# Layer 1 of a four-layer network: experts on routed, padded tiles of tokens behind the recurrent scan, with all their products in one gap of each step

### What is the reference?

```python
def step(h, xs):                       # 512 steps, h is 8 x 256
    xzt, xrt, xht = xs                 # x @ W_z, x @ W_r, x @ W
    z = jax.nn.sigmoid(xzt + h @ U_z + vz)
    r = jax.nn.sigmoid(xrt + h @ U_r + vr)
    hh = jnp.tanh(xht + r * h @ U + vh)
    h_new = (1.0 - z) * h + z * hh
    return (h_new, h_new)
...
probs = jax.nn.softmax(xm @ Wg, axis=-1)          # xm: 4096 x 256
topk_p, topk_i = jax.lax.top_k(probs, 2)
...
for e in range(8):                                 # xs: the 8192 (token, expert) rows, sorted by expert
    h = jax.nn.relu(xs @ W1[e] + b1[e])            # 256 -> 512
    ye = h @ W2[e] + b2[e]                         # 512 -> 256
    y = y + (e_sorted == e)[:, None] * ye
out = zeros.at[tok_idx].add(y * p_sorted[:, None])
```

### Which lines change?

The chunk becomes a slot of 64 steps (512 tokens). Each token is sent, by indirect DMA, to two rows of a buffer in DRAM that is sorted by expert and padded to 15 tiles of 128 rows; each tile has one expert. For each tile the kernel gathers that expert's weights by an indirect DMA (128 rows of 2308 float32, three buffers), loads the tile's rows, transposes them, makes 8 products of 128 columns and 4 of 256 columns, and stores the result to DRAM, from where the tokens gather their two rows, weigh them and are transposed back. A table made when the kernel is built spreads this over the steps of the next two slots, with the products only in the gap between the candidate and the new state (`credit` grows at odd positions alone). The loops over chunks become straight code. The bias of the scan becomes a bfloat16 product instead of a float32 one.

```diff
-def layer1(nc, sem, xT, cT, ident, condT, W, U, C, bias, Wg, W1, b1, W2, b2):
+def layer1(nc, sem, xT, ident, condT, W, U, C, bias, Wg, experts, gathers):
...
+    SLOT = 64
+    CHUNK = SLOT * B
+    NCH = T // SLOT
...
+    PAIRS = 2 * CT
+    NTILE = PAIRS + E - 1
+    ROWS = NTILE * P
...
+    FIRST = 2 * 22
+    POS = 2 * SLOT
+    fixed = {1: [("score", 0)], 16: [("rank", 0)]}
+    for t in range(CT):
+        fixed.setdefault(2 * (4 + t) + 1, []).append(("turn", t))
+        fixed.setdefault(2 * (35 + t) + 1, []).append(("back", t))
+    COST = {"score": 4, "rank": 2, "turn": 2, "back": 2, "take": 2, "up": 1, "down": 2}
+    stream = [("take", 0)]
+    for n in range(NTILE):
+        for c in range(HC):
+            stream += [("up", n, c, 0), ("up", n, c, 1)]
+            if c == 1:
+                stream += [("down", n - 1, 2), ("down", n - 1, 3)] if n else []
+                stream += [("take", n + 1)] if n + 1 < NTILE else []
+        stream += [("down", n, 0), ("down", n, 1)]
+    stream += [("down", NTILE - 1, 2), ("down", NTILE - 1, 3)]
+    total = sum(COST[i[0]] for i in stream) + sum(COST[i[0]] for v in fixed.values() for i in v)
+    late = {}
+    credit, done = 0.0, 0
+    for pos in range(FIRST, FIRST + POS):
+        credit += total / SLOT * (0.0 if pos % 2 == 0 else 1.0)
+        credit -= sum(COST[i[0]] for i in fixed.get(pos % POS, ()))
+        while done < len(stream) and (credit >= COST[stream[done][0]] or pos == FIRST + POS - 1):
+            late.setdefault(pos, []).append(stream[done])
+            credit -= COST[stream[done][0]]
+            done += 1
...
+        wbuf = [sb(f"wbuf{j}", [P, WIDTH]) for j in range(3)]
+        rows = [sb(f"rows{j}", [P, D]) for j in range(2)]
+        rowsT, hid, y = sb("rowsT", [P, 2, KC, P]), sb("hid", [P, 2, HC, P]), sb("y", [P, 2, D])
...
+                def load(n):
+                    m = g * NTILE + n
+                    if m >= 2:
+                        sp.wait_ge(turned, m - 1)
+                    sp.dma_start(rows[m % 2][:], xe[g % 2][n * P:(n + 1) * P, :]).then_inc(rows_in[m % 2], 16)
+                sp.wait_ge(sent, (g + 1) * PAIRS * 16)
+                if g >= 2:
+                    sp.wait_ge(got_in, (g - 1) * PAIRS * 16)
+                load(0)
+                load(1)
+                for n in range(NTILE):
+                    m = g * NTILE + n
+                    if n + 2 < NTILE:
+                        load(n + 2)
+                    sp.wait_ge(y_done, m + 1)
+                    sp.dma_start(ye[g % 2][n * P:(n + 1) * P, :], y[:, m % 2]).then_inc(stored[m % 2], 16)
...
+            def weights(m):
+                if not 0 <= m < NCH * NTILE:
+                    return
+                g, n = m // NTILE, m % NTILE
+                pool.wait_ge(tile_known, g + 1)
+                if m >= 3:
+                    pool.wait_ge(y_done, m - 2)
+                carry(pool, passed)
+                nc.gpsimd.indirect_dma_start(
+                    out=wbuf[m % 3][:], out_offset=None, in_=experts,
+                    in_offset=bass.IndirectOffsetOnAxis(ap=w_row[g % 2][:, n:n + 1], axis=0),
+                    bounds_check=E * P - 1, oob_is_err=False).then_inc(w_in[m % 3], 16)
+            def dispatch(g):
+                pool.wait_ge(placed, g + 1)
+                pool.wait_ge(send_ready, g * CT + CT)
+                if g >= 2:
+                    pool.wait_ge(turned, (g - 1) * NTILE)
+                carry(pool, passed)
+                for t in range(CT):
+                    for j in range(2):
+                        nc.gpsimd.indirect_dma_start(
+                            out=xe[g % 2], out_offset=bass.IndirectOffsetOnAxis(ap=goes[g % 2][:, 2 * t + j:2 * t + j + 1],
+                                                                         axis=0),
+                            in_=send[:, t, :], in_offset=None, bounds_check=ROWS - 1,
+                            oob_is_err=False).then_inc(sent, 16)
+            def collect(g):
+                for j in range(2):
+                    pool.wait_ge(stored[j], ((g + 1) * NTILE + 1 - j) // 2 * 16)
+                if g:
+                    pool.wait_ge(back_pre, g * CT)
+                carry(pool, passed)
+                for t in range(CT):
+                    for j in range(2):
+                        nc.gpsimd.indirect_dma_start(
+                            out=got[:, t, j, :], out_offset=None, in_=ye[g % 2],
+                            in_offset=bass.IndirectOffsetOnAxis(ap=goes[g % 2][:, 2 * t + j:2 * t + j + 1], axis=0),
+                            bounds_check=ROWS - 1, oob_is_err=False).then_inc(got_in, 16)
+            for g in range(NCH + 1):
+                m = g * NTILE
+                if g < NCH:
+                    dispatch(g)
+                    for n in range(3):
+                        weights(m + n)
+                if g:
+                    collect(g - 1)
+                if g < NCH:
+                    for n in range(3, NTILE):
+                        weights(m + n)
...
-                    nc.tensor.matmul(out, ident[:], spread(v[:, g, m, :], STEPS),
+                    nc.tensor.matmul(out, v3[:, g, m * P:(m + 1) * P], sel.rearrange("p s b -> p (s b)"),
...
+            def take(g, n):
+                m = g * NTILE + n
+                pe.wait_ge(rows_in[m % 2], m // 2 * 16 + 16)
+                misc_free(g, "take", n)
+                for k in range(KC):
+                    last = nc.tensor.transpose(misc[:, k, :], rows[m % 2][:, k * P:(k + 1) * P], ident[:])
                 last.then_inc(turned, 1)
...
+            def up_product(g, n, c, k):
+                m = g * NTILE + n
+                if k == 0:
+                    if c == 0:
+                        pe.wait_ge(rowsT_ready, m + 1)
+                        pe.wait_ge(w_in[m % 3], m // 3 * 16 + 16)
+                    if m * HC + c >= 2:
+                        pe.wait_ge(hid_ready, m * HC + c - 1)
+                last = nc.tensor.matmul(h_ps[c % 2][:, 0:P], wbuf[m % 3][:, k * H + c * P:k * H + (c + 1) * P],
+                                        rowsT[:, m % 2, k, :], start=(k == 0), stop=(k == KC - 1))
+                if k == KC - 1:
+                    last.then_inc(h_pre, 1)
+            def down_product(g, n, c):
+                m = g * NTILE + n
+                pe.wait_ge(hid_ready, m * HC + c + 1)
+                if c == 0 and m:
+                    pe.wait_ge(y_done, m)
+                last = nc.tensor.matmul(y_ps[:], hid[:, m % 2, c, :],
+                                        wbuf[m % 3][:, AT_W2 + c * D:AT_W2 + (c + 1) * D],
+                                        start=(c == 0), stop=(c == HC - 1))
+                if c == HC - 1:
+                    last.then_inc(y_pre, 1)
...
+            for slot in range(NCH + 2):
+                for s in range(SLOT):
+                    q = slot * SLOT + s
+                    p, at = q // STEPS % 2, q % STEPS * B
+                    if q < T:
                         pe.wait_ge(hi_ready, q + 1)
                         recur(0, p, at, hi)
                         pe.wait_ge(lo_ready, q + 1)
                         recur(0, p, at, lo).then_inc(r_pre, 1)
                         recur(1, p, at, hi)
                         recur(1, p, at, lo).then_inc(z_pre, 1)
-                    if g is not None:
-                        if s == 0:
-                            pe.wait_ge(c_ready, g * 3 + 3)
-                        for n in up_at(s, 1):
-                            up_product(g, n)
-                        for n in down_at(s, 1):
-                            down_product(g, n)
-                    if t0 is not None:
+                    ffn(slot, 2 * s)
+                    if q < T:
                         pe.wait_ge(rh_hi_ready, q + 1)
                         recur(2, p, at, rh_hi)
                         pe.wait_ge(rh_lo_ready, q + 1)
                         recur(2, p, at, rh_lo).then_inc(hh_pre, 1)
-                    if g is not None:
-                        if s == 0:
-                            route(g)
-                        if s == LAG:
-                            turn(g)
-                        for n in up_at(s, 2):
-                            up_product(g, n)
-                        for n in down_at(s, 2):
-                            down_product(g, n)
-                    if t0 is not None:
+                    ffn(slot, 2 * s + 1)
+                    half = q // STEPS + 1
+                    if half < T // STEPS:
                         j = s % STEPS
                         for piece in pieces[j * len(pieces) // STEPS:(j + 1) * len(pieces) // STEPS]:
-                            project(1 - p, (t0 + (p + 1) * STEPS) * B, piece)
-                if g is not None:
-                    finish(g)
...
-            chunk(0, None)
-            pe.wait_ge(f_loaded, 16 * (3 + 2 * E))
-            with hinted_loop(nc, pe, NCH - 1) as i:
-                chunk(i * CSTEPS + CSTEPS, i)
```

(285 more changed lines are left out.)

234 lines of the change are left out of this document (97 added, 137 removed).

### What did one profiled run look like?

One profiled execution on the slowest core, in us unless ns is written; L12 is line 12 of the kernel. 1 busy time (PEld: TensorE's weight loads), 2 busy tenths in 40 slices (PEclk: granted clock), 3 DMA queues, 4 the chain that ended last, 5 costly groups with the idle time before them and its releaser, 6 DMA issues. The chain is left out here.

```text
span 6103.4 us, 212261 instructions
## 1 busy us (share of the span) xinstructions
PE 5187.2 (85%) x86214; PEld 4367.4 (72%) x86214; DVE 2510.2 (41%) x13830; ACT 1628.2 (27%) x9188; POOL 361.9 (6%) x340
## 2 busy tenths in 40 slices
PE   6774689999999999989999825996699999999566
PEld 6773178888888888877878723664588888889233
DVE  1115844444443443423444431222555555555221
ACT  2221322222223222222222100110244444444111
POOL 0000000000000000000000021002100000000154
PEclk9999669999999999997999957997555555555688
DMA  0000020000000000000000012222200000000144
GB/s 33 2 2 15 0 73 2 2 2 2 2 2 2 2 2 2 2 27 2 2 2 2 4 51 69 61 62 75 60 4 4 4 4 4 4 4 4 54 91 75
DMA packets 90102, 125.58 MB, mean 21 GB/s; under 512 B 14812, under 2 KB 76516, under 8 KB 89018
## 3 DMA queue, kind: packets, MB, share of 16 engines
q1 hardware_dynamic: 65704, 77.67, 4.1%
q0 software_dynamic: 18432, 30.03, 2.5%
q10 hardware_dynamic: 5138, 5.25, 0.2%
HBM read 80.81 MB, written 35.66 MB: 19 GB/s over the span
## 5 line engine op out<-in xcount | busy, mean ns | idle before, releaser
L820 PE MATMUL l_ps_h<-c_T,l_w 128*128 (+1 forms) x2048 | 619.8, 429 | 10.2 <-ACT l_hid L932 10.2
L319 PE MATMUL l_ifg<-l_lo,l_wp 128*128 128x8 f16 x12288 | 567.6, 169 | 33.8 <-issue 33.8
L319 PE MATMUL l_ifg<-l_hi,l_wp 128*128 128x8 f16 x12288 | 559.9, 169 | 6.5 <-DVE l_hi L408 4.5
L835 PE MATMUL l_ps_y<-l_w,l_hid 128*128 128x256 f32 x2048 | 562.7, 398 | 0.0
L319 PEld LDWEIGHTS l_ifg<-l_hi,l_wp 128*128 128x128 f16 x12288 | 451.0, 105 | 105.1 <-DVE l_hi L408 105.1
L319 PEld LDWEIGHTS l_ifg<-l_lo,l_wp 128*128 128x128 f16 x12288 | 462.9, 105 | 34.7 <-issue 34.6
L820 PEld LDWEIGHTS l_ps_h<-c_T,l_w 128*128 128x128 f32 x2048 | 380.5, 206 | 47.9 <-ACT l_hid L932 11.7
L362 ACT ACTIVATE l_s_if<-l_ifg 128x16 f32<-128x16 f32 x1024 | 187.4, 183 | 697.7 <-PE l_ifg L319 635.7
L835 PEld LDWEIGHTS l_ps_y<-l_w,l_hid 128*128 128x128 f32 x2048 | 349.9, 189 | 28.4
L397 DVE TENSOR_TENSOR l_fc<-l_s_if,l_cell 128x8 f32<-128x8 f32 x1024 | 171.3, 167 | 390.2 <-ACT l_s_if L362 390.2
L298 PE MATMUL l_ifg<-x_T,l_wx 128*128 (+1 forms) x792 | 303.0, 488 | 21.3 <-DVE l_wx L382 21.3
(11 more groups left out here) (353 smaller groups left out, 11407.0 us busy)
## 6 DMA issues: line engine op xcount, KB each, us to landing
l2e_w<-in_L_ffn_W_dram SPq DMA_DIRECT2D x21, 1024.0 KB, 13.5
l3e_w<-in_L_ffn_w_dram SPq DMA_DIRECT2D x48, 256.0 KB, 3.4
l_w<-in_L_ffn_W_dram SPq DMA_DIRECT2D x16, 512.0 KB
expert_in<-l2r_zeros SPq DMA_DIRECT2D x1, 5124.0 KB
l2e_rows<-expert_in SPq DMA_DIRECT2D x7, 732.0 KB
expert_out<-l2e_y ACTq DMA_DIRECT2D x7, 732.0 KB
x_T<-in_xT_dram SPq DMA_DIRECT2D x1, 4096.0 KB, 12.6
out_dram<-l2c_xn SPq DMA_DIRECT2D x8, 512.0 KB, 3.3
```

The costliest lines, as they stand in the source:

```text
L319: last = nc.tensor.matmul(sums(p, g, m)[:, at:at + B], wp[:, part, k, cols(g, m)], state[j][:, k], start=False, stop=True, skip_group_chec ...
L820: last = nc.tensor.matmul(h_ps[n % 2][:], w1[:, e, k, c * P:(c + 1) * P], cT[:, k, bass.ds(g * CHUNK, CHUNK)], start=(k == 0), stop=(k == ...
L835: last = nc.tensor.matmul(y_ps[t][:, 0, :], hid[:, e % DEPTH, c, t * P:(t + 1) * P], w2[:, e, c, :], start=(c == 0), stop=(c == HC - 1))
```

### How long did it take before?

| | |
|---|---|
| median of 3 runs (lowest, highest) | 6105.12 us (6095.8, 6125.65) |
| the profiled execution: time, span | 6105.19 us, 6103.4 us |
| TensorE busy, share of the span | 5187.2 us, 85% |
| VectorE, ScalarE, GpSimd busy | 2510.2, 1628.2, 361.9 us |
| products of layer 1's experts, L820 and L835 | 2048 each, mean 429 and 398 ns |
| DMA moved | 125.58 MB, mean 21 GB/s |

### What happened to the run time?

The kernel now needs 1.2% more time.

| | before | after |
|---|---|---|
| median (lowest, highest) | 6100.65 us (6095.8, 6125.65) | 6176.14 us (6162.65, 6191.68) |
| ratio | | 1.0116, 95% interval 1.0079 to 1.0153 |
| layer 1, from its first load to the first of layer 2 | 770.7 to 2721.0, 1950 us | 768.4 to 2823.6, 2055 us |
| all 512 steps of its scan | 1854 us, 3.63 us a step | 1875 us, 3.67 us a step |

The change made the kernel 1.2% slower. Layer 1 alone is 105 us longer; the layers behind it gave some 30 us back, nearly all in layer 2's scan, whose program the change does not touch.

What follows compares the result with a forecast made beforehand. It took layer 1's loop as bounded by TensorE; with experts' work cut, steps near latency: 224 + 1065 + 20 + 165 us, together 1474 against 1923, 450 less: 5655 us, range 5560 to 5850.

Steps and rivals of the forecast that it cites:

- 2.5 us at full clock: Layer 1's scan: each of 426 steps with expert products was estimated at 2.5 us, near its latency, 1065 us together.
- a half clock: Named risk: if the clock stayed at half through the slots, steps of 3.2 us would give about 300 us back.
- The 86 steps without products: Layer 1's steps before the products start: about 86 at 2.6 us, 224 us.
- 1.11 us for four: Price of four expert products of 256 columns in the loop before, giving 0.14 us per unit of 128 columns.
- the weights' gather: Strongest way to slower: each of 120 gathers taking 15 us unhidden would bind the slots, giving about 6300 us.
- The work after the scan: Layer 1's tail: some 20 tiles at 6 us each plus sending and collecting, 165 us against 67.
- the gap behind the candidate would hold the products: Layer 1's step: 0.64 us of products behind the candidate, where the chain should leave about that much of TensorE idle.
- late rows: Layer 1's sum: an allowance of 20 us for late rows and table work.

### Why was the prediction wrong?

The forecast was 5655 us, 7% faster; measured were 6176.14 us, 1.2% slower.

**The main cause is TensorE's clock.** In the 426 steps that carry tile products the granted clock was 0.58, that is, 1.2 GHz for most of the time, where the loop before ran at 0.95. The changed kernel's own trace prices it: 283 steps wholly at half clock took 4.03 us on average, 68 at full clock 2.77 us. Adding 1024 columns of products that nobody reads to each of these steps lifted the clock to 0.94 and brought the kernel to 5875 us, 3.8% faster than before and 301 us faster than the change alone. With them 380 steps ran at full clock instead of 68, at 2.91 us each, longer than the 2.77 us without the added work; so the clock brought the gain, and not the delay. The straight code, the gathers and the new bias product are in that run too, with 123 GB/s of DMA against 98, so that none of them by itself held the clock down. So the change did cut the work, and most of the rest was then done at half clock. What it is in the changed stream of products that let the clock fall (fewer columns, narrower products, their order) was not separated; shown is that added products raised it again.

**The step that failed: "2.5 us at full clock".** The forecast took each step with products at full clock. It named a half clock as a risk and set it aside because layer 2's scan, also with products in its gaps, holds 0.92. That scan has other products and other gaps, and its clock did not carry over; the nearer rows, the steps of this same scan without products, had 0.50 and 0.57. 426 steps at 3.87 instead of 2.5 us are 582 us. The 86 steps without products, put at 224 us, took 229 us, so nearly all of the error is in the steps with them.

**A term that was half its size: the product.** "1.11 us for four" products was read from a row of four records, but a float32 product leaves two records, as the counts show (1024 products, 2048 records in L820). So the row held two products, a unit of 128 columns cost 0.28 us and not 0.14, and the loop before issued four products, 8 units, a step and not eight, 16 (the description of the kernel before has the same error: two products stand in each of its gaps, not four). In the changed kernel a unit took 0.22 to 0.27 us at full clock and some 0.43 us at half clock. With it go two errors of the sum: the step at full clock is 2.79 us and not 2.5, 124 us over 426 steps, and the half-clock step is 4.0 and not 3.2 us. Of the 582 us, the remaining 458 us (3.87 against 2.79 us) are the clock's.

**Right: the weights' gather.** The way to slower that was named, gathers of 15 us, did not happen: weights landed after a median of 6.0 us. The work after the scan, some 20 tiles counted with 6 us each, was put at 165 us and took 147; the 6 us a tile had no row behind it, so that this came near is in part luck.

**Wrong too: that the gap behind the candidate would hold the products.** The forecast expected the chain to leave about as much of TensorE idle there as they need. In the steps read it does not: the products of the next step started 0.4 us after the new state was ready at full clock, and 1.5 us after it at half clock. Giving half of the products to the gap before the candidate brought 6017 us, 159 us less than the change, at a clock of 0.65; about half of that goes with 62 more steps at full clock, the rest with shorter steps at the same clock. The clock remains the larger part of the loss, since with the changed placement and a clock of 0.87 the time is 5841 us.

The sum with measured terms: 5655 + 582 + 5 for the steps without products - 18 for the tail - 20 for late rows that the 3.87 us already hold = 6204 us; less the 31 us that the layers behind gave back, 6173 us.

The Trainium skill, "TensorE: Matmul & The Clock Gate", section "What's actually happening", says that the half clock is the default and that activity releases it. The runs agree as far as added products raised the clock from 0.57 to 0.94; that the half clock needs an idle engine they do not show, since TensorE was busy for 94% of the stretch at 0.58.

### What carries over to other kernels?

When a change takes products away from TensorE in a loop that is bound by a chain over several engines, price its steps at both clock levels, from rows of the same kind of step, before counting the gain; a busy share of 94% is no sign of a full clock. If the granted clock falls after such a cut, a small dose of unread products in an idle gap is a cheap test of the cause. Count the records of a float32 product before dividing a row by them.

### What did the runs show of the hardware that was not expected?

- Less work took longer: the changed layer has 2880 records of expert products against 4096, and its scan took 1875 against 1854 us, at a clock of 0.58 against 0.95 in the steps with products.
- Twelve half-precision products of only 8 columns a step raised the granted clock from 0.57 to 0.74.
- Gathers of 128 rows of 9.2 KB each (1.18 MB) landed in 6.0 us at the median beside a running scan, at 98 GB/s from 1200 to 2300 us, and the steps without products took 2.7 us in straight code against 2.6 us before.
- The scan of layer 2, unchanged in its program, took 710 us before (2738 to 3448) and 682 us after (2840 to 3522); what moved it was not tried and stays open.
